# A decoder layer on one core: weight splits by half blocks, expert scales kept unsplit, the residual sum and the last group's feed-forward by halves, and a new order of the steps

**Profiler page.** The page is one execution under the profiler, slowest core; times in us unless marked ns, Lnnn a source line. Parts: engine busy times, 40 slices in busy tenths (PEclk is TensorE's granted clock), DMA queues, the critical chain, the costliest instruction groups (busy, mean ns, idle before and its releaser), DMA issues.

```text
span 359.2 us, 7880 instructions
## 1 busy us (share of the span) xinstructions
PE 323.3 (90%) x2803; PEld 237.8 (66%) x2803; DVE 255.0 (71%) x828; ACT 190.0 (53%) x375; POOL 133.9 (37%) x217
## 2 busy tenths in 40 slices
PE   4997989897989999989999999999898997999992
PEld 3896866586765687767657698677475665754561
DVE  0693287135789955879999565989984778798646
ACT  2922733831148777531677865415689726536440
POOL 3352385973531124251472332423442243210311
PEclk9998999998999999999999999999999999899997
DMA  7946872454484012569451008982600045300001
GB/s 252 381 166 175 232 157 73 105 173 128 151 242 107 6 37 68 152 190 259 102 153 47 5 11 254 274 184 59 157 9 13 2 120 138 94 32 5 0 0 58
DMA packets 26119, 42.86 MB, mean 119 GB/s; under 512 B 7437, under 2 KB 17817, under 8 KB 23777
## 3 DMA queue, kind: packets, MB, share of 16 engines
q1 hardware_dynamic: 25769, 41.82, 41.5%
q10 hardware_dynamic: 312, 0.55, 0.4%
HBM read 29.58 MB, written 12.32 MB: 117 GB/s over the span
## 4 chain that ended last, share of the span: by engine, by line
PE 37%; DVE 34%; DMA 9%; issue 6%; SPq 4%; ACT 4%; POOL 4%; ACTq 0%; POOLq 0%; DVEq 0%
DVE x L948 7%; PE bank_a L1048 5%; DVE nma L865 4%; PE bank_a L1050 4%; PE bank_a L1049 4%; SPq L435 4%; PE bank_b L1233 3%; DMA out_dram<-x 3%; DVE wL L1017 2%; DMA ks<-scr_k 2%; DVE stb L829 2%; DVE x L965 2%; PE bank_a L1168 2%; PE bank_a L1137 2%; PE bank_a L1062 2%
## 5 line engine op out<-in xcount | busy, mean ns | idle before, releaser
L948 DVE CUSTOM_DVE_ANT_0 x<-bank_b,mraw 128x128 bf16<-128x128 f32 x192 | 42.3, 285 | 2.2 <-DMA out_dram<-x 1.5
L865 DVE TENSOR_REDUCE nma<-bank_a 128x4 f32<-128x512 f32 x64 | 40.0, 681 | 1.5 <-PE bank_a L1137 1.3
L741 ACT ACTIVATE pa<-bank_a 128x512 f32<-128x512 f32 x64 | 35.9, 598 | 8.7 <-PE bank_a L1154 6.8
L1048 PE MATMUL bank_a<-xH,wH 128*128 128x256 f32 x128 | 37.7, 294 | 0.7 <-DVE wL L1017 0.7
L1049 PE MATMUL bank_a<-xL,wH 128*128 128x256 f32 x128 | 36.5, 285 | 0.0
L1050 PE MATMUL bank_a<-xH,wL 128*128 128x256 f32 x128 | 36.5, 285 | 0.0
L606 POOL TENSOR_TENSOR qkp<-qr,qkp 128x512 bf16<-128x512 f32 x16 | 18.8, 1178 | 41.2 <-DVE qkp L861 41.2
L749 ACT ACTIVATE pb<-bank_b 128x512 f32<-128x512 f32 x54 | 29.9, 600 | 7.6 <-PE bank_b L1224 3.7
L712 ACT ACTIVATE qkp<-bank_a,bqk 128x256 bf16<-128x256 f32 x32 | 13.3, 471 | 33.9 <-PE bank_a L1050 23.8
L856 DVE SCALAR_TENSOR_TENSOR qr<-bank_a,bqk,qkp 128x256 f32<-128x256 f32 x32 | 14.0, 478 | 22.2 <-ACT qkp L712 22.1
L585 POOL TENSOR_SCALAR rsb<-mvb 128x1 f32<-128x1 f32 x16 | 3.7, 234 | 68.0 <-DVE mvb L831 68.0
(11 more groups left out here) (211 smaller groups left out, 808.4 us busy)
## 6 DMA issues: line engine op xcount, KB each, us to landing
wraw<-in_L_attn_attn_qkvw_dram SPq DMA_DIRECT2D x3, 1024.0 KB, 9.5
scr_q<-qkp SPq DMA_DIRECT2D x8, 384.0 KB, 3.0
qs<-scr_q SPq DMA_DIRECT2D x8, 384.0 KB, 4.5
scr_k<-qkp SPq DMA_DIRECT2D x8, 384.0 KB, 3.0
ks<-scr_k SPq DMA_DIRECT2D x8, 384.0 KB, 6.4
scr_x<-xp SPq DMA_DIRECT2D x8, 384.0 KB, 2.8
qx<-scr_x SPq DMA_DIRECT2D x8, 384.0 KB, 4.3
qs<-scr_q SPq DMA_DIRECT2D x8, 256.0 KB, 4.7
```

The lines of the kernel that those rows point to most:

```text
L741: act.activation(pa[:, n % NP, :], pa_bank(i, *step)[:], ACT.Exp, scale=HD ** -0.5).then_inc(*ra.is_empty(i, *step))
L865: dve.tensor_reduce(nma[:, b, 4 * j:4 * j + 4], pa_bank(i, *step)[:].rearrange("p (m t) -> p m t", m=KT), AX.X, ALU.max, negate=True).then ...
L948: last = dve.tensor_tensor_reduce(unread[:, part * P:(part + 1) * P], pb_bank(i, *step)[:, r * P:(r + 1) * P], mraw[:], -1.0, -LOWEST, ALU ...
L1048: pe.matmul(dst, lh, rh, start=kt == 0, stop=False)
```

**Starting point.**

| what | value |
|---|---|
| median of 3 runs | 362.21 us |
| the profiled execution's own time | 361.09 us |
| its span in the profile | 359.2 us |
| PE busy | 323.3 us (90%) |
| DVE busy | 255.0 us (71%) |
| ACT busy | 190.0 us (53%) |
| POOL busy | 133.9 us (37%) |
| chain that ended last | PE 37%, DVE 34%, DMA 9%, issue 6%, SPq 4% |

**Reference program.**

```python
x = _layernorm(x + attn(x, qkvw, qkvb, ow, ob))          # 32 heads, softmax(q k / 4) v
x = _layernorm(x + xattn(x, ctx, ctx, mask))             # 32 query heads, 8 key/value heads
routing   = softmax(xf @ gate_w.T)                       # [tokens, 8]
in_scale  = routing @ in_channel_scale                   # [tokens, 512]
out_scale = routing @ out_channel_scale
out = xf * in_scale @ sign(weight).T * out_scale + bias
x = _layernorm(x + out)
```

**Modification.** The first weight block is loaded in four transfers, one per 128 rows. The split of the query and key weights goes by pieces of 256 columns, each a step of its own, with the low parts shared out between VectorE and GpSimd by `LOWS`. The first step of the table is now the first piece, ahead of the transposes of x, and `ldk:0 ldk:1` come before `ldq:1`. The expert scales are no longer split into fp32r parts: they are float32 operands of 8 rows, the routing's exponentials are transposed undivided, and the product is divided once, by the square of their sum. Of the residual sum of the cross attention GpSimd takes the first half, and the statistics are made per half. For group 3, `cx`, `is` and `ff` go by halves, as do the final normalisation and the stores.

```diff
-WSPLIT = KT // 2
+LOWS = (2, 3, 3, 3, 2)
+HALF = H // 2
+LAST = NG - 1
 ORDER (the start, and the end):
-    C0.small A0.xt:0 A0.xt:1 C0.w:0 C0.w:1 A0.lc C0.w:2 A0.q:0 A0.q:1 A0.ldq:0 A0.q:2 A0.q:3 A0.ldq:1 A0.v:0 A0.ldk:0
-    B0.cp:0 A0.ldk:1 A0.v:1 A1.xt:0 A1.xt:1 B0.ctx:0 C0.vs C0.ow A1.q:0 A1.q:1 A0.s:0,0 A0.s:0,1 A0.s:0,2 C0.sign
...
-    B3.cx:0 B3.ot:1,1 B3.rl:0 B3.rt:0 B3.rr:0 B3.n2:1 B3.cx:1 B3.is:0 B3.rl:1 B3.rt:1 B3.rr:1 B3.os:0 B3.is:1 B3.os:1
-    B3.ff:0 B3.ff:1 B3.n3:0 B3.n3:1
+    C0.w:0 A0.xt:0 A0.xt:1 C0.small A0.lc C0.vs B0.cp:0 C0.w:1 C0.w:2 C0.w:3 C0.w:4 A0.q:0 A0.q:1 A0.v:1 A0.ldq:0
+    A0.q:2 A0.q:3 A0.ldk:0 A0.ldk:1 A0.ldq:1 A0.v:0 A1.xt:0 A1.xt:1 B0.ctx:0 C0.ow C0.mask A1.q:0 A1.q:1 A0.s:0,0
...
+    B3.ot:1,0 B3.pv:1,1 B3.n2:0 B3.cx:0,0 B3.cx:0,1 B3.ot:1,1 B3.rl:0 B3.rt:0 B3.rr:0 B3.n2:1 B3.cx:1,0 B3.cx:1,1
+    B3.is:0,0 B3.is:0,1 B3.rl:1 B3.os:0 B3.rt:1 B3.ff:0,0 B3.rr:1 B3.is:1,0 B3.is:1,1 B3.os:1 B3.ff:0,1 B3.ff:1,0
+    B3.ff:1,1 B3.n3:0 B3.n3:1
 loads:
-            sp.dma_start(wraw[:, :, 0:H], wv[:, :, 0:H]).then_inc(ld_w[0], 16)
+            for kt in range(KT):
+                sp.dma_start(wraw[:, kt, 0:H], wv[:, kt, 0:H]).then_inc(ld_wq[kt], 16)
 C.w on ScalarE, VectorE, GpSimd:
-                    for kt in range(KT):
-                        act.activation(*w_views(wH, wraw, kt, blk), ACT.Copy).then_inc(w_high, 1)
+                    for kt in range(KT):
+                        if piece < 2:
+                            act.wait_ge(ld_wq[kt], 16)
+                        act.activation(*w_views(wH, wraw, kt, piece), ACT.Copy).then_inc(w_high, 1)
-                    for kt in range(KT if blk == 1 else WSPLIT):
+                    for kt in range(LOWS[piece]):
...
+                        dve.tensor_tensor(low, raw, high_view(kt, piece), ALU.subtract).then_inc(w_low, 1)
 A.q on TensorE:
-                    if i == 0 and j % 2 == 0:
-                        pe.wait_ge(w_low, WSPLIT + KT * (j // 2))
-                        pe.wait_ge(w_low_p, KT - WSPLIT)
+                    if i == 0:
+                        pe.wait_ge(w_low, sum(LOWS[:j + 1]))
+                        pe.wait_ge(w_low_p, KT * (j + 1) - sum(LOWS[:j + 1]))
 fillers:
-                        for _ in range(8 if name == "xt" else 30):
+                        for _ in range(24 if name == "xt" else 20):
...
-                    for _ in range(14):
-                        pe.transpose(dst[:, 0:P], idf[:], idf[:])
 B.ot on GpSimd (u == 0) and VectorE (u == 1):
+                    pool.tensor_tensor(by_head(x2[:, b, :])[:, 0:2], by_head(x2[:, b, :])[:, 0:2], tile_permuted(x1[:, b, :])[:, 0:2], ALU.add).then_inc(half_sum[b], 1)
...
-                        dve.tensor_tensor(by_head(x2[:, b, :]), by_head(x2[:, b, :]), tile_permuted(x1[:, b, :]), ALU.add).then_inc(ln_b[b], 1)
-                        deviations(2 * i, x2[:, b, :], b)
+                        dve.tensor_tensor(by_head(x2[:, b, :])[:, 2:4], by_head(x2[:, b, :])[:, 2:4], tile_permuted(x1[:, b, :])[:, 2:4], ALU.add).then_inc(ln_b[b], 1)
+                        dve.wait_ge(ln_b[b], 6 * i + 1)
+                        dve.bn_stats(stb[:, b, 1], x2[:, b, HALF:]).then_inc(ln_b[b], 1)
+                        dve.wait_ge(half_sum[b], 2 * i + 2)
+                        aggregate(2 * i, b)
 B.rr on VectorE:
-                    dve.reciprocal(rl[:, b:b + 1], sl[:, b:b + 1]).then_inc(route_step[b], 1)
-                    dve.tensor_scalar(rt[:, b, :], el[:, b, :], rl[:, b:b + 1], None, ALU.mult).then_inc(route_step[b], 1)
-                    dve.tensor_copy(rts[:, b, 0:4:2, :].bitcast(F32R), whole).then_inc(route_step[b], 1)
-                    dve.tensor_tensor(rts[:, b, 1:4:2, :], whole, rts[:, b, 0:4:2, :], ALU.subtract).then_inc(route_made[b], 1)
+                    dve.tensor_tensor(rl[:, b:b + 1], sl[:, b:b + 1], sl[:, b:b + 1], ALU.mult).then_inc(route_made[b], 1)
+                    dve.reciprocal(rl2[:, b:b + 1], rl[:, b:b + 1]).then_inc(route_made[b], 1)
 B.rr, B.is, B.os on TensorE:
-                    pe.wait_ge(route_made[b], i + 1)
-                    pe.transpose(dst[0:4 * E, 0:P], rts[:, b].rearrange("p k e -> p (k e)"), idf[:]).then_inc(*rb.is_full(i, *step))
+                    rb.wait_emptied(pe, i, "rt", b)
+                    pe.transpose(dst[0:E, 0:P], el[:, b, :], idf[:]).then_inc(*rb.is_full(i, *step))
-                        last = pe.matmul(dst[:, kt * P:(kt + 1) * P], icS[:, kt * P:(kt + 1) * P], rT[:, tokens(b)], start=kt == 0, stop=kt == KT - 1,
+                        last = pe.matmul(dst[:, k * P:(k + 1) * P], icf[:, kt * P:(kt + 1) * P], rT[:, tokens(b)], start=k == 0, stop=True,
-                    pe.matmul(dst[:], rT[:, tokens(step[1])], ocS[:], start=True, stop=True).then_inc(*rb.is_full(i, *step))
+                    pe.matmul(dst[:], rT[:, tokens(step[1])], ocf[:], start=True, stop=True).then_inc(*rb.is_full(i, *step))
 B.ff on VectorE, group 3:
+                        dve.scalar_tensor_tensor(scaled[:, part], pb_bank(i, *step)[:, 0:HALF], rl2[:, b:b + 1], scaled[:, part],
+                                                 ALU.mult, ALU.mult).then_inc(*rb.is_empty(i, *step))
...
+                        dve.tensor_tensor(x2[:, b, part], scaled[:, part], x2[:, b, part], ALU.add).then_inc(y_half[b], 1)
...
+                        dve.bn_stats(stb[:, b, h], x2[:, b, part]).then_inc(ln_b[b], 1)
 B.n3 on SyncE, group 3:
+                        sp.dma_start(out[GB * i + b][:, 0:HALF], x2[:, b, 0:HALF]).then_inc(out_stored[b], 16)
...
+                        sp.dma_start(out[GB * i + b][:, HALF:], x2[:, b, HALF:]).then_inc(out_stored[b], 16)
```

More of the change, by code:

```diff
@@ L58 @@
[L58 to L72, removed]
@@ new lines @@
+    A0.s:1,6 A0.pv:0,1 A0.s:1,7 A0.st:0,3 A0.pv:0,2 A0.st:0,4 A0.pv:0,3 A0.st:0,5 A0.st:0,6 A0.mt:1 A0.pv:0,4
+    A0.st:0,7 A0.pv:0,5 A0.pv:0,6 A0.pv:0,7 A0.ot:0,0 A0.ot:0,1 A0.st:1,0 A0.st:1,1 A0.st:1,2 A0.ct:0 A0.pv:1,0
+    A0.st:1,3 A0.st:1,4 A0.pv:1,1 A0.pv:1,2 A0.pv:1,3 A0.xb A0.op:0 A0.st:1,5 A0.st:1,6 A0.n1:0 A0.pv:1,4 A0.st:1,7
+    C0.rows B0.ldc:0 A1.ldq:0 A0.pv:1,5 A0.pv:1,6 A1.ldq:1 A0.pv:1,7 B0.xt:0 A0.ot:1,0 A0.ot:1,1 A1.q:2 B0.ldx:0
+    A0.ct:1 B0.ctx:1 A1.q:3 A1.ldk:0 A0.op:1 A1.xb A1.ldk:1 B0.s:0,0 B0.s:0,1 B0.s:0,2 A1.v:1 A0.n1:1 B0.s:0,3 B0.xt:1
@@ L357, in decoder_layer @@
         ld_small, ld_mask, ld_ow, ld_fw, ld_cs = (sem(n) for n in ("ld_small", "ld_mask", "ld_ow", "ld_fw", "ld_cs"))
-        ld_w = [sem(f"ld_w{k}") for k in range(3)]
+        ld_wq = [sem(f"ld_wq{kt}") for kt in range(KT)]
+        ld_w = {k: sem(f"ld_w{k}") for k in (1, 2)}
         ld_ob, ld_fb, ld_next, vb_split = sem("ld_ob"), sem("ld_fb"), sem("ld_next"), sem("vb_split")
@@ L383, in decoder_layer, with earlier, parts_of, tiles_of @@
         ln_b, rstd_step_b, rstd_b, x2_made, x2_biased = seq_sems("ln_b", "rstd_step_b", "rstd_b", "x2_made", "x2_biased")
-        top_made, route_step, route_made = seq_sems("top_made", "route_step", "route_made")
+        half_sum, y_half = seq_sems("half_sum", "y_half")
+        top_made, route_made = seq_sems("top_made", "route_made")
         zh_made, zl_made, y_made, out_stored = seq_sems("zh_made", "zl_made", "y_made", "out_stored")
+        def earlier(name, b, place):
+            return sum(step[0] == "B" and step[2:4] == (name, b) for step in ORDER[:place])
+        def parts_of(i):
+            return ((0,), (1,)) if i == LAST else ((),)
+        def tiles_of(i, step):
+            return range(2 * step[2], 2 * step[2] + 2) if i == LAST else range(KT)
         def permuted(ap):
@@ L493, in _ @@
                     if i == 0:
-                        sp.wait_ge(w_low, 2 * WSPLIT + KT)
-                        sp.wait_ge(w_low_p, 2 * (KT - WSPLIT))
+                        sp.wait_ge(w_low, sum(LOWS))
+                        sp.wait_ge(w_low_p, len(LOWS) * KT - sum(LOWS))
                     else:
@@ L555, in _ @@
                                pattern=[[-1, P]], channel_multiplier=1).then_inc(idents, 1)
-            pool.memset(half[:], -0.5).then_inc(picks, 1)
+            pool.memset(half[:], -0.5).then_inc(halves, 1)
             pool.memset(gT[:], 0.0).then_inc(gate_zeros, 1)
             pool.memset(va[:], 1.0).then_inc(ones_a, 1)
-            pool.memset(pick[:, 0:1], 0.0).then_inc(picks, 1)
-            pool.memset(pick[:, 1:2], 1.0).then_inc(picks, 1)
-            pool.wait_ge(picks, 3)
-            pool.memset(pick[0:2 * E, 0:1], 1.0).then_inc(picks, 1)
-            pool.memset(pick[0:2 * E, 1:2], 0.0).then_inc(picks, 1)
             pool.memset(vx[:], 1.0).then_inc(ones_b, 1)
@@ L585, in rstd @@
                 pool.tensor_scalar(rs[:, 0:1], mv[:, 1:2], EPS, None, ALU.add).then_inc(step_done, 1)
+                if n == 0:
+                    pool.wait_ge(halves, 1)
                 pool.wait_ge(step_done, n + 1)
@@ L634, in _ @@
                     split_max(i, b, 3 * i, rb, nmb, npb, nrb, max_split_b[b], max_parts_b[b])
```

(79 more changed lines are left out.)

235 lines of the change are left out of this document (119 added, 116 removed), and 27 rows, old and new, of the table UNREAD.

**Outcome.** The edit saved 1.6% of the run time.

The changed kernel takes 355.98 us (median; 355.61 to 357.36), the kernel before 362.17 us (361.53 to 362.82). The ratio is 0.9836, with a 95% interval of 0.9804 to 0.9868: 5.9 us faster. The profiled execution took 357.36 us, the longest of the four; its span is 354.9 us.

A forecast was written before the change was run, and what follows sets the result against it. It took VectorE to bound the start, VectorE and TensorE both near full in the middle. Head 5 us, middle nothing net, tail 2 us: 362.2 - 5 - 2 = 355.2 us, range 350.5 to 360.5 us.

The forecast's parts named there:

- 5 us from the head: Start of the kernel: earlier query split (3.5 us) and key loads freed from the second query load (1.5 us) give 5 us.
- nothing net from the middle: Middle: VectorE's savings against dearer float32 scale products, both engines near full; 0, give or take 3 us.
- 2 us from the tail: End: shorter residual sum, fewer VectorE routing steps, earlier first feed-forward piece, halves pipelined; 2 us in all.
- VectorE's query split 3.5 us earlier: Head: fewer low parts on VectorE, two in formerly idle time, start the query split 3.5 us earlier than 23.56 us.
- 1.5 us from the order of the loads: Head: key loads no longer behind the second query load's three issues of 2.30 us; 1.5 us of it counted.
- The cost side: Middle, TensorE: full float32 scale products, if twice or thrice the 0.50 us fp32r product, cost 0.5 to 1 us for each of sixteen.
- The 7 us on the other side: Middle, VectorE: half the 1.19 us residual sum for each of eight sequences, plus routing steps, saves some 7 us over the kernel.
- The strongest way to a slower kernel: Middle: float32 scale products each stretch it 0.7 us, 11 us in all, ending at 366 us; chance of slower 0.08.
- The shorter residual sum: Tail: the residual sum is shorter by 0.6 us, one part of the 2 us counted there.

The follow-up runs named there:

- two kernels with the same tail steps: Changed kernel with the residual sum whole on VectorE, 0.9878, and changed kernel with fillers and context copy moved in the head, 0.9806, ratios to the kernel before.

**Why the prediction was right, and where its terms were off.**

The forecast was 355.2 us (350.5 to 360.5), by 5 us from the head, nothing net from the middle and 2 us from the tail. The kernel takes 355.98 us instead of 362.17, a ratio of 0.9836 (0.9804 to 0.9868).

**The main cause is the head.** With the new head alone, the weights split by half blocks and the key loads ahead of the second query load, the kernel before went to 0.9888 (0.9833 to 0.9943), 4.1 us (2.1 to 6.0) of the 5.9. In the profiles the first reduction of the scores starts at 45.33 instead of 49.50 us, 4.2 us earlier, and the gain is kept to the end. The forecast had 7 us in all and 5.9 came; that the sum fits is in part luck, since in the profiles the middle gained 2.6 us where nothing was expected, and the tail lost 2.5 us where 2 us of gain were expected.

**VectorE's query split 3.5 us earlier: right as a time, too large as a gain.** It starts at 20.16 us instead of 23.56, 3.4 us earlier. Not all of it went on: TensorE, idle for 3.08 us before the small transposes, fell to 1.2 GHz, and its first projection waited behind unread transposes until 15.65 us, so that VectorE in turn waited 1.45 us for it and the query store left only 2.1 us earlier. Filling that idle time did not help. With the first projection at 10.90 us TensorE waited 4.04 us behind it for VectorE's low parts, the key store went out at 35.34 us as before the edit (35.30), and the ratio was 0.9806, not told apart from 0.9836.

**1.5 us from the order of the loads: too small.** The two key loads moved ahead of the second query load, alone, gave 0.9934 (0.9899 to 0.9969), 2.4 us, and brought the first reduction from 49.50 to 46.54 us. The prediction counted the issue time of SyncE (2.30 us) and took part of it. What it left out are the transfers: behind the query load the key loads took 8.1 us from issue to landing (median of six), ahead of it 5.3 us, and TensorE's wait of 0.72 us for them before the first scores was gone. For the other term of the head, the 3.5 us, 1.7 us are left by subtraction (4.1 less 2.4); the weight pieces were not run alone, so that is not shown.

**Nothing net from the middle: about right, but as a balance of large terms.** The profiles show 2.6 us less, about as much as two profiles of the same middle differ (287.3 and 285.3 us). The cost side was named rightly: the float32 output-scale product takes 1.12 us where fp32r took about 0.5, some 0.6 us more, and the input-scale product 1.15 instead of 0.66 us, within the 0.5 to 1 us that was said. Done in single fp32r (without the low parts), they make the changed kernel 6.6 us faster, 0.9654, a little less than sixteen times 0.5 us. The 7 us on the other side came out smaller: VectorE's busy time fell by 4.9 us over the whole kernel (255.0 to 250.1), and it was not a matter of busy time alone, as the prediction had it. Moving GpSimd's half of the residual sum back to VectorE cost 1.5 us, with overlapping intervals. What mattered is how operations and order fit: the changed operations in the old order took 369.6 us (1.0197), the old scale operations in the new order 394.3 us (1.0851), where TensorE waited 20.5 us in eight places for VectorE's routing split and some 9 us went to the place of the scale split on GpSimd. The strongest way to a slower kernel, float32 products that stretch the middle by 11 us, is what the old order shows: with it the float32 products cost 10 us (369.6 against 359.4 us in single fp32r). The prediction had no argument on the order, and was right there by the outcome only.

**2 us from the tail: wrong in size, in the profile in sign.** From the last reciprocal to the end it took 24.9 us instead of 22.4. The shorter residual sum came as said (0.66 us for 1.19), and the first feed-forward piece starts 9.3 us after the last reciprocal instead of 13.5. But the last piece, which the end waits for, starts 19.1 us after it instead of 15.8. What was left out is that the float32 products stand in the tail as well, where TensorE is the bound, and that the clock can fall there: in this profile it was 1.2 GHz from 337.8 to 348 us. Where it fell later, in two kernels with the same tail steps, the tail took 21.6 us, 0.8 us better than before; in single fp32r, with TensorE at 2.4 GHz to its last product, 19.8 us. Halving the steps is not at fault: with whole steps, float32 products and 2.4 GHz to the last product it took 23.4 us, 1.0 us more than before. Why the clock falls in one kernel and not in the other stays open. The other executions of the changed kernel took 355.6 to 356.1 us at a mean clock of 0.972 to 0.974, the profiled one 357.36 us at 0.966; that fits a shorter stretch at the low clock, but their tails were not profiled.

No kernel here that computes all that the reference asks is clearly faster than the changed one.

**What to carry to other kernels.**

On engines that take their steps in order, a table of steps and the operations in it are one design: test a change of either in both orders before judging it, since here the new operations in the old order took 13 us more than in the new one, the old scale operations in the new order 37 us more (some 9 of them from one badly placed step), and the two together left the middle about where it was. Look first at what stands ahead of the first critical transfer; a load moved behind it gave 2.4 us for one token. An operand kept in float32 that saves a few tenths on one engine can be paid for on another: count its products where that engine is the bound, above all at the end.

**What the runs showed of the hardware.**

In the tail of the changed kernel TensorE's clock fell to 1.2 GHz while its records show it busy (2.00 of 2.00 us in each window of 2 us from 338 to 344 us), and it stayed there for some 10 us. What it had done before were float32 products of 8 rows (1.15 us from 334.40, 1.12 us from 335.84), among unread matmuls. With the same table and single fp32r products it stayed at 2.4 GHz. That the float32 products bring it down is not shown: in the kernel with whole steps in the tail the same products ran from 334.6 and 339.6 us, and the clock was 1.00 up to the last matmul. Thirteen more unread matmuls of 512 columns did not prevent the fall, and the low stretch was then some 4 us. The clock goes with the spread of one kernel's times: of six executions of the kernel before with the new head, two took 355.1 and 355.4 us at a mean clock of 0.978 and 0.987, and four took 358.5 to 359.0 us at 0.969 to 0.974. Which of the two is the cause was not tested.

A load issued ahead of another lengthened the time in which the later one landed: 8.1 us for the key loads behind the query load, 5.3 us ahead of it (medians of six).
